# Reordering SyncE's queue around the packing of attention heads, with padded projection rows in DRAM

**Profile.** The page is one execution under the profiler, slowest core; times in us unless marked ns, Lnnn a source line. Parts: engine busy times, 40 slices in busy tenths (PEclk is TensorE's granted clock), DMA queues, the critical chain, the costliest instruction groups (busy, mean ns, idle before and its releaser), DMA issues.

```text
span 773.1 us, 17968 instructions
## 1 busy us (share of the span) xinstructions
PE 671.0 (87%) x5438; PEld 544.2 (70%) x5439; DVE 431.7 (56%) x933; ACT 332.4 (43%) x693; POOL 295.3 (38%) x330
## 2 busy tenths in 40 slices
PE   1777699797988898989889999999999889889985
PEld 0546466565666665666448888888888888889984
DVE  6756878676687777787513444444444434334342
ACT  1342267565666666666643223333332323333331
POOL 6000155333333334320000647469000466656666
PEclk9675599899899999999859999999999999999998
DMA  9472586867677877776015433332111333334442
GB/s 282 149 227 76 140 225 201 208 173 203 181 200 190 210 191 212 191 200 175 17 34 165 135 132 133 115 132 78 54 54 35 116 123 128 115 110 132 126 137 82
DMA packets 85330, 111.91 MB, mean 145 GB/s; under 512 B 10960, under 2 KB 73296, under 8 KB 85296
## 3 DMA queue, kind: packets, MB, share of 16 engines
q1 hardware_dynamic: 78304, 89.57, 40.8%
q0 software_dynamic: 6992, 21.90, 9.0%
HBM read 71.31 MB, written 39.58 MB: 143 GB/s over the span
## 4 chain that ended last, share of the span: by engine, by line
PE 50%; SPq 13%; DMA 11%; issue 8%; DVE 8%; POOL 6%; ACT 3%; POOLq 0%; DVEq 0%; ACTq 0%
PE ps L1409 21%; PE ps L1156 7%; DMA QP<-mm 5%; PE ps L1250 4%; PE ps L1274 4%; PE ps L1436 4%; SPq L382 3%; DMA qk_d<-stag 3%; PE ps L1203 2%; PE ps L1500 2%; PE ps L1210 2%; DVE mx L986 2%; SPq L373 2%; SPq L371 2%; SPq L370 2%
## 5 line engine op out<-in xcount | busy, mean ns | idle before, releaser
L986 DVE TENSOR_REDUCE mx<-ps 128x2 f32<-128x512 f32 x256 | 163.1, 679 | 16.1 <-PE ps L1226 15.4
L1250 PE MATMUL ps<-QP,KP 50*128 50x256 f32 x512 | 106.9, 329 | 32.3 <-DMA QP<-mm 20.8
L1250 PEld LDWEIGHTS ps<-QP,KP 50*128 50x128 f32 x512 | 74.6, 201 | 69.5 <-issue 40.5
L1226 PE MATMUL ps<-KP,QP 48*128 48x256 f32 x512 | 105.9, 328 | 2.8 <-DVE mx L986 2.6
L1409 PE MATMUL ps<-WHI,xTf 128*128 x312 | 101.0, 406 | 0.6 <-ACT xTf L774 0.6
L1436 PE MATMUL ps<-xT,SHI 128*128 128x256 f32 x512 | 88.4, 285 | 0.9 <-ACT xT L795 0.8
L736 ACT ACTIVATE late<-ps 128x512 f32<-128x512 f32 x128 | 72.5, 591 | 29.4 <-PE ps L1250 29.0
L1226 PEld LDWEIGHTS ps<-KP,QP 48*128 48x128 f32 x512 | 73.8, 199 | 4.7 <-DVE mx L986 3.8
L1436 PEld LDWEIGHTS ps<-xT,SHI 128*128 128x128 f32 x512 | 73.7, 194 | 1.3 <-issue 1.0
L736 ACT ACTIVATE PT<-ps 128x512 f32<-128x512 f32 x128 | 69.7, 596 | 10.9 <-PE ps L1250 10.4
L1094 DVE TENSOR_TENSOR hTs<-ps,hTs 128x512 fp32r<-128x512 f32 x39 | 27.0, 692 | 79.8 <-ACT hTs L786 79.8
(11 more groups left out here) (164 smaller groups left out, 1368.5 us busy)
## 6 DMA issues: line engine op xcount, KB each, us to landing
qk_d<-stag SPq DMA_DIRECT2D x32, 512.0 KB, 3.7
QP<-qk_d SPq DMA_DIRECT2D x64, 128.0 KB
KP<-qk_d SPq DMA_DIRECT2D x64, 128.0 KB
WRAW<-in_wgu POOLq DMA_DIRECT2D x16, 512.0 KB, 5.1
xin<-xs_d SPq DMA_DIRECT2D x39, 128.0 KB, 2.1
ys_d<-yb SPq DMA_DIRECT2D x39, 128.0 KB, 1.7
x_all<-in_x SPq DMA_DIRECT2D x4, 1024.0 KB, 9.7
xn_d<-xnr SPq DMA_DIRECT2D x8, 512.0 KB, 3.0
```

The costliest lines, as they stand in the source:

```text
L986: v.reduce_max(mx[:, w % 2, at_h:at_h + 2, j], SA[c % 3], AX.X).then_inc(s_reduced, 1)
L1226: return mmul(SA[c % 3][:, h, :], QP[s][rows, col + j * P:col + (j + 1) * P], KP[s][rows, col:col + N], start=True, stop=True, tile_positi ...
L1250: return mmul(ps[:, ST + c % 2, h * N:(h + 1) * N], KP[s][rows, col + kt * P:col + (kt + 1) * P], QP[s][rows, col:col + N], start=True, st ...
```

**Timings so far.**

- median of 3 runs: 774.73 us (769.2 to 778.73)
- profiled execution, its span: 774.72 us, 773.1 us
- busy share of the span: PE 87%, DVE 56%, ACT 43%, POOL 38%
- chain that ended last: PE 50%, SyncE's queue 13%, DMA 11%, issue 8%, DVE 8%
- L1250 MATMUL ps<-QP,KP (scores, transposed): 106.9 us busy; 32.3 us idle before, 20.8 of it for DMA QP<-mm
- L986 TENSOR_REDUCE mx<-ps (row maxima): x256, 679 ns each
- L965 stag<-ps,bqk,stag (low parts of q and k): x64, 480 ns each

**Computes.**

```python
xn = _layernorm(x, axis=-1)                      # x: 16 x 256 x 256, float32
# attention, 16 heads of 16
q = (xn @ Wq + bq).reshape(Bn, Nn, H, d)         # k and v likewise
scores = jnp.einsum('bnhd,bmhd->bnmh', q, k) / math.sqrt(d)
att = jax.nn.softmax(scores, axis=2)
s = jnp.einsum('bnmh,bmhd->bnhd', att, v).reshape(Bn, Nn, Dn) + xn
# feed-forward: top-1 of 8 experts with a sigmoid score, and a shared expert
g = _silu(shared(xn) + routed_sum(xn))
out = x + s * g
```

**Change tried.** The store of unit w+4 moves ahead of the packing of unit w+3 in SyncE's step. The four maximum-row DMAs become two, each for both halves. The store of the attention output moves to odd steps and waits for an older unit. The tile OTs has two buffers. VectorE computes the first maximum of a step (`ahead(0)`) before the low parts. Rows of qk_d are padded by 16 elements, so that the four heads of a partition are read as four pieces of 1 KB.

```diff
--- before.py
+++ after.py
@@ -76,7 +76,7 @@
         xs_d = nc.dram_tensor("xs_d", [SLOTS * P, D], F32, kind="Internal").ap()
         ys_d = nc.dram_tensor("ys_d", [SLOTS * P, D], F32, kind="Internal").ap()
         s_d = nc.dram_tensor("s_d", [T, D], F32, kind="Internal").ap()
-        qk_d = nc.dram_tensor("qk_d", [UNITS, 2, 2, P, N], F32, kind="Internal").ap()
+        qk_d = nc.dram_tensor("qk_d", [UNITS, 2, 2, P, N + 16], F32, kind="Internal").ap()
 
 
         ident = sb("ident", [P, P])
@@ -161,7 +161,7 @@
         RW = sb("RW", [P, KD, EC])
         bqk = sb("bqk", [P, 2, 2])
         bvb = sb("bvb", [P, D])
-        OTs = sb("OTs", [P, 2, N])
+        OTs = sb("OTs", [P, 2, 2, N])
         rden = sb("rden", [P, 16])
         sst = sb("sst", [P, 2, D])
         xr = sb("xr", [P, 2, D])
@@ -348,7 +348,7 @@
                 s, _ = slot_use(i, w)
                 sp.wait_ge(qk_hi, count(i, w, 1, 1))
                 sp.wait_ge(qk_lo, count(i, w, 1, 1))
-                sp.dma_start(qk_d[bass.ds(count(i, w), 1), :, :, :, :].rearrange("u a l p t -> p (u a l) t"),
+                sp.dma_start(qk_d[bass.ds(count(i, w), 1), :, :, :, 0:N].rearrange("u a l p t -> p (u a l) t"),
                              stag[:, w % 2, :, :, :].rearrange("p a l t -> p (a l) t").bitcast(F32)).then_inc(qk_out[s], 16)
 
             def pack(i, w):
@@ -361,11 +361,11 @@
                 sp.wait_ge(qk_out[s], stored)
 
                 def part(a, l0, l1, half):
-                    return qk_d[bass.ds(u, 1), a, l0:l1, :, :].rearrange("u l (d b h) t -> (u l d) b (h t)",
-                                                                        b=2, h=UH // 2)[:, half, :]
+                    return qk_d[bass.ds(u, 1), a, l0:l1, :, 0:N].rearrange("u l (d b h) t -> (u l d) b h t",
+                                                                         b=2, h=UH // 2)[:, half, :, :]
 
                 def place(t, half, r0, r1):
-                    return t[s][HALF * half + r0:HALF * half + r1, :].bitcast(F32)
+                    return t[s][HALF * half + r0:HALF * half + r1, :].rearrange("p (h t) -> p h t", t=N).bitcast(F32)
                 for half in range(2):
                     sp.dma_start(place(QP, half, 0, 2 * DH), part(0, 0, 2, half)).then_inc(packed[s], 16)
                     sp.dma_start(place(QP, half, 2 * DH, 3 * DH), part(0, 0, 1, half)).then_inc(packed[s], 16)
@@ -376,11 +376,9 @@
                 s, _ = slot_use(i, w)
                 sp.wait_ge(m_hi, count(i, w, 1, 1))
                 sp.wait_ge(m_lo, count(i, w, 1, 1))
-                for half in range(2):
-                    for l in range(2):
-                        row = HALF * half + MROW + l
-                        sp.dma_start(QP[s][row:row + 1, :].bitcast(F32).rearrange("o (r q) -> o r q", q=P),
-                                     mm[8 * half:8 * half + 8, l, :].bitcast(F32)).then_inc(m_in[s], 16)
+                for l in range(2):
+                    sp.dma_start(QP[s][MROW + l:MROW + l + HALF + 1:HALF, :].bitcast(F32)
+                                 .rearrange("b (r q) -> b r q", q=P), mm[:, l, :].bitcast(F32)).then_inc(m_in[s], 16)
 
 
             store_xn(0)
@@ -411,10 +409,13 @@
             def step(i, w):
                 m, b = w % 2, i * 2 + w // 2
                 first = isinstance(i, int) and RING * i + w == 0
+                if m == 1 and not (isinstance(i, int) and RING * i + w == 1):
+                    sp.wait_ge(normed, count(i, w, 1, -1))
+                    store_s(b - 1)
+                if not first and exists(i, w, AHEAD - 1):
+                    store_qk(i, w + AHEAD - 1)
                 if exists(i, w, 3):
                     pack(i, w + 3)
-                if not first and exists(i, w, AHEAD - 1):
-                    store_qk(i, w + AHEAD - 1)
                 if exists(i, w, 1):
                     max_rows(i, w + 1)
                 if m == 0 and exists(i, w, 6):
@@ -422,9 +423,6 @@
                     if not (isinstance(i, int) and i == 0):
                         sp.wait_ge(xr_ready, b * 4 + 8)
                     rows(b + 3, (w // 2 + 1) % 2, xst, xst_in)
-                if m == 0 and not first:
-                    sp.wait_ge(normed, count(i, w, 1, 0))
-                    store_s(b - 1)
 
             def store_s(b):
                 sp.dma_start(s_d[bass.ds(b * N, N), :].rearrange("(j p) c -> p j c", p=P), sst[:, :, :])\
@@ -600,7 +598,7 @@
                     if w == 0 and loads:
 
                         s, use = slot_use(i, 1)
-                        pool.wait_ge(m_in[s], use * 64)
+                        pool.wait_ge(m_in[s], use * 32)
                         load_half(i, i, half_in)
                     if w == 1 and loads:
                         pool.wait_ge(half_in, i * 32 + 32)
@@ -703,7 +701,7 @@
                 act.wait_ge(mt_ready, count(i, w, 1, 1))
                 if not (isinstance(i, int) and RING * i + w == 0):
                     s, use = slot_use(i, w - 1) if w % RING else (RING - 1, i + w // RING)
-                    act.wait_ge(m_in[s], use * 64)
+                    act.wait_ge(m_in[s], use * 32)
                 a_.mul(mm[:, 0, :], ps[0:16, TRN, 0:P], -1.0).then_inc(m_hi, 1)
 
 
@@ -738,8 +736,8 @@
 
             def o_copy(i, w, gr):
                 act.wait_ge(pv_done, count(i, w, 2, gr + 1))
-                wait(act, ot_ready, count(i, w, 1, 0))
-                a_.activation(OTs[:, gr, :], ps[:, PV, gr * N:(gr + 1) * N], ACT.Copy).then_inc(o_copied, 1)
+                wait(act, ot_ready, count(i, w, 1, -1))
+                a_.activation(OTs[:, w % 2, gr, :], ps[:, PV, gr * N:(gr + 1) * N], ACT.Copy).then_inc(o_copied, 1)
 
             def step(i, w):
                 first = isinstance(i, int) and RING * i + w == 0
@@ -1056,11 +1054,11 @@
                 def ahead(c):
                     if exists(i, w, 2):
                         reduce_chunk(i, w + 2, c)
+                ahead(0)
                 if not first and exists(i, w, AHEAD - 1):
                     lo_parts(i, w + AHEAD - 1)
                 if exists(i, w, 1):
                     max_lo(i, w + 1)
-                ahead(0)
                 ahead(1)
                 ahead(2)
                 ahead(3)
@@ -1241,7 +1239,7 @@
                 s, use = slot_use(i, w)
                 gr, kt, half = c // 4, c // 2 % 2, c % 2
                 if c == 0:
-                    pe.wait_ge(m_in[s], use * 64)
+                    pe.wait_ge(m_in[s], use * 32)
                 wait(pe, exp_done, count(i, w, 8, c - 1))
                 rows = slice(HALF * half, HALF * half + MROW + 2)
 
@@ -1281,7 +1279,7 @@
                 for gr in range(2):
                     for j in range(2):
                         c = (2 * gr + j) * P
-                        ins = transpose(ps[:, TRN, c:c + P], OTs[:, gr, j * P:(j + 1) * P])
+                        ins = transpose(ps[:, TRN, c:c + P], OTs[:, w % 2, gr, j * P:(j + 1) * P])
                 ins.then_inc(ot_ready, 1)
 
 
```

**Estimate beforehand.** SyncE's queue, not TensorE, was taken to set attention's pace; the change would close a ring of likeliest 11.1 us against 9.84, so 1.25 us more in some 28 steps, 35 us: 808 us, between 772 and 836.

**Effect.** The edit cost 4.3% of the run time.

The changed kernel takes 806.74 us (median of 4 runs, 803.65 to 813.92), the kernel before 774.83 us beside it (median of 4): a ratio of 1.0431, 95% interval 1.0336 to 1.0526. It is slower, by 31.9 us.

What follows compares the result with a forecast made beforehand.

Steps and rivals of the forecast that it cites:

- The ring: In attention, packing waits for the store, this for low parts, these for a maximum needing landed rows: 10.6 to 11.8 us.
- The length of the ring: Time of one such turn in attention, likeliest 11.1 us, against 9.84 us a unit in the kernel before.
- The two row issues: Maximum-row DMAs on SyncE's queue, two left of four, behind packing: 1.35 us together.
- The other terms: In attention: maximum 0.65 us, low parts 2 x 0.48, semaphore 0.15, store 0.55, packing 4.0.
- The sum: Attention: 1.25 us more in each of some 28 steps, 35 us, not taken back later; 808 us forecast.
- The base of 9.84 us a unit: Attention's time for half a batch's heads in the kernel before, against which the forecast set 11.1 us.
- The price of the reads: Packing's reads of 1 KB in place of 4 KB, claimed to cost nothing.
- The old limit: SyncE's queue set attention's pace: packing waited 26.3 us for stored projections, through pack, store, landing and next pack.
- The strongest way to the other side: Attention's rows land so early that TensorE never waits, most of its 20.8 us goes: about 750 us; over 2% faster 0.18.

**Why the prediction was right, and where its terms were off.**

**The main cause.** Storing projections ahead of packing on SyncE's in-order queue put packing, which needed nothing of this step, behind a wait for the step's own low parts; VectorE's new order tied those to the landing of the maximum rows that the queue issues last. That closed a ring through the landing, 10.47 us long in the step that was read, at the full granted clock, where a unit took 9.59 us before; 10.65 us was the mean over attention. Shown by experiment: the changed kernel took 806.74 us, 1.0431 of the kernel before; with only the queue's order put back in it 758.74 us (0.9832), with only VectorE's order put back 786.16 us (1.0169); and these two orders alone, put into the kernel before, took that from 769.13 to 824.47 us (1.0668). Undoing the queue's order gives back the larger part. Neither order was run by itself in the kernel before.

**The ring and its direction: right.** The prediction said that packing would wait for the store, the store for the low parts, and these for a maximum that TensorE feeds only once the rows have landed. The trace after shows that order line by line, and 106.3 us of waiting for the low parts, in 27 steps, on the queue. The Trainium skill's page "DMA: Bandwidth & Descriptors" (Anatomy of one DMA — SWDGE (gpsimd) path) says that DMA engines do not wait on semaphores and that the wait is held by the issuing sequencer before dispatch; the section is on GpSimd's path, and the trace agrees for SyncE's queue: whatever stood behind the waiting store in program order, packing first, was issued after it.

**The length of the ring: 0.6 us too long.** 11.1 us were forecast as likeliest, 10.47 measured in one step. The two row issues took 1.09 us, not 1.35, since an issue for both halves took 0.51 us and not the 0.64 of the old form; the rows released TensorE 2.40 us after the last issue, where the forecast had 2.5 to the landing and 0.3 more to the start. The other terms held: packing 4.11 against 4.0, maximum and low parts with hand-over 1.71 against 1.76.

**The sum: right in size, in part by luck.** 1.25 us more in each of 28 steps made 35 us and 808 us; in the profiled executions it was 1.06 us more in each of 31 steps, 33.0 us of attention, and the medians differ by 31.9 us. The base of 9.84 us a unit came from a stretch (130 to 370 us) that held the slow steps; over all of attention it was 9.59. With that base and 31 steps the forecast ring of 11.1 us would have added 47 us, some 822 us: a ring taken too long and a base taken too long offset each other. The direction and the range did not hang on that.

**What the prediction left out.** It let the ring end in the rows alone. The packed heads close it too: TensorE waited 23.8 us for them and 22.2 us for the rows. Both hang on the same store, so the time came out; what a saving on the rows alone would bring was not forecast by this sum and not tested by itself.

**The price of the reads: right.** 1 KB reads were priced at nothing. With 4 KB reads and all else as changed the kernel took 811.91 us, 1.0531 of the kernel before against 1.0431, no gain.

**The old limit: not shown.** The prediction began with packing's wait for a landed store (26.3 us) as what set the old pace. With the queue's old order and all else as changed that wait was 45.8 us, and yet a unit took 9.26 us and not 9.59. So the total of that wait does not tell the pace; what limited the kernel before was not tested, and the forecast's slowdown did not need it.

**The strongest way to the other side.** The prediction saw about 750 us if the rows landed so early that TensorE never waited. With packing first this nearly happened: TensorE's waits for rows were 11.2 us, against 20.8 before, and the kernel took 758.74 us. That is 1.7% below the kernel before (0.9755 to 0.9909), so something among the other parts gains; which of the two row issues, the later output store, the second OTs buffer or VectorE's order it is was not tried.

**What to carry to other kernels.**

On a queue that issues in order, an item may be moved up only past items that wait for the same thing or something later: what the mover waits for, all behind it wait for too. Before swapping, follow the wait of the moved item back through every engine; if it reaches the landing of something that the same queue issues later in the same turn, a ring is closed, and its length, summed from rows, is the new period if it is longer than the old one, whatever the engines' busy shares say. A removed wait (26.3 us in its stretch) is a poor measure of the gain, since the kernel ran fastest (758.74 us) with the queue's old order and that wait at 45.8 us.

**What the runs showed of the hardware.**

What an issue cost on SyncE's queue did not follow its bytes. In the kernel before the DMAs of 4 KB, each from 8 partitions of SBUF into one row, took 0.64 us each (median); in the kernel after those of 8 KB, from 16 partitions into two rows, took 0.51 us each (median); packing DMAs of 64 and 128 KB from DRAM mostly took 0.32 to 0.38 us. Which part of the form decides was not tested.

A wait on a landing can be paid twice. With VectorE's order put back (the 786.16 us kernel), an expert's weights were loaded over a packing, from 311.41 us, with the DMA engines at 1.00, and a packing DMA issued at 316.78 us released TensorE only 7.06 us later, where the median from issue to landing is 3.3 us. That the weights made it late is read from this stretch, not tested by a run. The piece of the chain of work that ended last, two moments of the timeline, a product in a later step, and the busy time by stretch (PE, PEld, DVE, ACT and POOL busy, granted TensorE clock, DMA share, GB/s):

```profile
316.78 7.06 DMA KP<-qk_d
```

```profile
323.96 0.57 PE L1248 MATMUL ps<-QP,KP 50*128 50x256 f32 x1 [4.26 <-DMA KP<-qk_d]
...
325.12 1.93 PE L1272 MATMUL ps<-PT,V 128*32 128x256 f32 x16
```

```profile
341.21 1.07 PE L1272 MATMUL ps<-late,V 128*32 128x256 f32 x16
```

```profile
312.00:320.00 8.00, 7.52 (x83) 5.38 (x75) 6.43 (x13) 5.34 (x12) 4.25 (x7) 1.00 1.00 245
320.00:324.00 4.00, 0.04 (x2) 0.04 (x2) 1.16 (x3) 0.78 (x3) 2.62 (x2) 0.95 0.93 249
324.00:336.00 12.00, 12.00 (x87) 8.10 (x87) 6.23 (x12) 5.00 (x10) 3.80 (x7) 0.59 0.55 111
336.00:346.00 10.00, 9.05 (x94) 6.21 (x92) 7.61 (x16) 7.01 (x16) 3.46 (x4) 1.00 0.66 178
```

TensorE is idle for 4 us with the DMA engines at 0.93, and then has a granted clock of 0.59 for 12 us, mostly the lower of its two levels (1.2 and 2.4 GHz): the 16 products with V that start at 325.12 us take 1.93 us, and 1.07 us at 341.21 us, in a stretch at 1.00. So the wait was paid once as 4 us of standing still and again as slower matmuls. The Trainium skill's page "TensorE: Matmul & The Clock Gate" (Part 1) has an idle engine at the lower level and activity releasing the higher; this stretch agrees.
